# Two of four logits chunks copied out of PSUM by ScalarE, with one VectorE maximum over the copies

### What is the reference?

```python
def _top_p_attention(X, W1, W2, W3):
    q = X @ W1.T @ W2.T
    k = X @ W3.T
    logits = q @ k.T / TAU
    probs = jax.nn.softmax(logits, axis=-1)
    idx = jnp.argsort(-probs, axis=-1)
    sp = jnp.take_along_axis(probs, idx, axis=-1)
    cs = jnp.cumsum(sp, axis=-1)
    keep_sorted = cs - sp < TOP_P
    rows = jnp.arange(probs.shape[0])[:, None]
    mask = jnp.zeros(probs.shape, dtype=bool).at[rows, idx].set(keep_sorted)
    A = probs * mask
    return A / jnp.maximum(A.sum(-1, keepdims=True), 1e-12)
...
for n in range(STEPS):          # STEPS = 2
    A = _top_p_attention(Xa, W1, W2, W3)
    Xf = R @ Xf                 # R: adj plus identity, rows normalised
    Xa = A @ Xa
    Z = Z + Xf @ U1[n].T + Xa @ U2[n].T
```

### What was edited?

For every tile from the fourth of a step on, ScalarE copies chunks 0 and 1 of the logits from PSUM to SBUF, right after it has copied out a transposed tile. VectorE no longer takes these two from PSUM; it runs one operation over their 2048 columns in SBUF, in place, with the maximum. Chunks 2 and 3, and the first three tiles of each step, stay as they were.

```diff
--- before.py
+++ after.py
@@ -100,7 +100,7 @@
         row_inv = sb("row_inv", [P, NT])
         kept_inv = sb("kept_inv", [P, NT])
         kept = sb("kept", [P, NT])
-        chunk_max = sb("chunk_max", [P, NC])
+        chunk_max = sb("chunk_max", [P, 2 * NC])
         neg_max = sb("neg_max", [P, BUFS])
         stat = sb("stat", [P, 6, NT])
         moment = sb("moment", [P, 3 * NT])
@@ -172,6 +172,8 @@
         k_ca_placed = sem("k_ca_placed")
         logits_ready = sem("logits_ready")
         logits_taken = sem("logits_taken")
+        logits_copied = sem("logits_copied")
+        copies_taken = sem("copies_taken")
         max_ready = sem("max_ready")
         exp_ready = sem("exp_ready")
         masked = sem("masked")
@@ -237,6 +239,15 @@
                        [(1, t + late, m) for t in range(NT) for late, m in ((2, 0), (1, 2), (2, 1)) if t + late < NT])
         guess_count = {one: i + 1 for i, one in enumerate(guess_order)}
 
+        def copied(tile, c):
+            return c < 2 and tile % NT >= 3
+
+        def copies_before(tile):
+            return 2 * ((tile // NT) * (NT - 3) + max(0, tile % NT - 3))
+
+        def takes_before(tile):
+            return NC * tile - copies_before(tile)
+
         def passes(step, t):
             return PASSES[0] * t if step == 0 else PASSES[0] * NT + PASSES[1] * t
 
@@ -391,12 +402,20 @@
                                    x_t[n % 2], start=True, stop=True)
                 mm.then_inc(qk_ready, 1)
 
+            def free_of_chunk(n):
+
+                tile, c = n // NC, n % NC
+                if copied(tile, c):
+                    pe.wait_ge(logits_copied, copies_before(tile) + c + 1)
+                else:
+                    pe.wait_ge(logits_taken, takes_before(tile) + c + 1 - (2 if copied(tile, 0) else 0))
+
             def logits_of(step, t, chunks=range(NC)):
 
                 for c in chunks:
                     n = NC * NT * step + NC * t + c
                     if n >= 2:
-                        pe.wait_ge(logits_taken, n - 1)
+                        free_of_chunk(n - 2)
                     for b in range(2):
                         dst = ps_logits[:, c % 2, b * BANK:(b + 1) * BANK]
                         cols = slice((2 * c + b) * BANK, (2 * c + b + 1) * BANK)
@@ -592,6 +611,14 @@
                 act.activation(unused[:], bufs[:, buf, :], ACT.Sign, scale=-1.0, bias=point[:, buf, 3:4],
                                accum_out=raw[:, buf, 2:3]).then_inc(eval_ready, 1)
 
+            def copy_logits(step, t):
+
+                n, buf = NT * step + t, t % BUFS
+                for c in range(2):
+                    act.wait_ge(logits_ready, NC * n + c + 1)
+                    act.activation(bufs[:, buf, c * CHUNK:(c + 1) * CHUNK], ps_logits[:, c % 2, :], ACT.Copy)\
+                        .then_inc(logits_copied, 1)
+
             def take_turned(step, t):
                 base, par = fill_of_turn(step, t), t % 2
                 for f in range(NB):
@@ -668,6 +695,8 @@
                         copy_adj(step, p - 1)
                     if odd and p > 0:
                         copy_att(step, p - 1)
+                    if t + 3 < NT:
+                        copy_logits(step, t + 3)
                     if step == 0 and t + 1 < NT:
                         evaluate(step, t + 1)
                     if t + 2 < NT:
@@ -972,20 +1001,38 @@
             def take(step, t, c):
 
                 n, buf = NT * step + t, t % BUFS
+                col = c if t < 3 else NC + c - 1
                 dve.wait_ge(logits_ready, NC * n + c + 1)
                 if c == 0 and n >= BUFS:
                     last = n - BUFS
                     dve.wait_ge(turn_full, fill_of_turn(last // NT, last % NT) + NB)
+                if c == 2 and t >= 3:
+                    last = n - BUFS
+                    if last >= 0:
+                        dve.wait_ge(turn_full, fill_of_turn(last // NT, last % NT) + NB)
                 if c == 0 and n > 0:
                     dve.wait_ge(max_ready, n)
                 dve.tensor_scalar(bufs[:, buf, c * CHUNK:(c + 1) * CHUNK], ps_logits[:, c % 2, :], 1.0, None,
-                                  ALU.mult, ALU.max, accum_out=chunk_max[:, c:c + 1]).then_inc(logits_taken, 1)
+                                  ALU.mult, ALU.max, accum_out=chunk_max[:, col:col + 1]).then_inc(logits_taken, 1)
+
+            def maximum_of_copies(step, t):
+
+                n, buf = NT * step + t, t % BUFS
+                half = bufs[:, buf, 0:2 * CHUNK]
+                dve.wait_ge(logits_copied, copies_before(n) + 2)
+                dve.wait_ge(max_ready, n)
+                dve.tensor_scalar(half, half, 1.0, None, ALU.mult, ALU.max, accum_out=chunk_max[:, NC:NC + 1])\
+                    .then_inc(copies_taken, 1)
+
+            maxima_with_copies = chunk_max[:, NC:NC + 3]
 
             def maximum(step, t):
                 n, buf = NT * step + t, t % BUFS
-                dve.wait_ge(logits_taken, NC * n + NC)
-                dve.tensor_reduce(neg_max[:, buf:buf + 1], chunk_max[:], AX.X, ALU.max, negate=True)\
-                    .then_inc(max_ready, 1)
+                dve.wait_ge(logits_taken, takes_before(n) + (NC if t < 3 else 2))
+                if t >= 3:
+                    dve.wait_ge(copies_taken, step * (NT - 3) + t - 2)
+                dve.tensor_reduce(neg_max[:, buf:buf + 1], chunk_max[:, 0:NC] if t < 3 else maxima_with_copies, AX.X,
+                                  ALU.max, negate=True).then_inc(max_ready, 1)
 
             assert NC == 4
 
@@ -1113,7 +1160,9 @@
                 ahead = t + 3 < NT
 
                 def take_two(c):
-                    if ahead:
+                    if ahead and c == 0:
+                        maximum_of_copies(step, t + 3)
+                    if ahead and c == 2:
                         take(step, t + 3, c)
                         take(step, t + 3, c + 1)
```

### What does the profiler show before the change?

One profiled execution on the slowest core, in us unless ns is written; L12 is line 12 of the kernel. 1 busy time (PEld: TensorE's weight loads), 2 busy tenths in 40 slices (PEclk: granted clock), 3 DMA queues, 4 the chain that ended last, 5 costly groups with the idle time before them and its releaser, 6 DMA issues.

```text
span 2093.1 us, 27167 instructions
## 1 busy us (share of the span) xinstructions
PE 1674.2 (80%) x8358; PEld 1260.7 (60%) x8476; DVE 1850.1 (88%) x4393; ACT 1420.7 (68%) x1619; POOL 1295.5 (62%) x2395
## 2 busy tenths in 40 slices
PE   2649999959999999999554958945999599999991
PEld 1317777747777777777322746733776477777770
DVE  4869999999999999995648999999999999999967
ACT  2657777748888888883647847844887488887821
POOL 0266566526666666661248867888788888888812
PEclk9869999979999999999966989977999799999995
DMA  4005555525555555555101212211222232222232
GB/s 131 1 1 169 166 172 176 177 93 175 174 175 176 176 176 177 171 169 174 50 1 35 90 46 86 86 52 35 86 86 86 74 94 86 86 86 87 86 109 62
DMA packets 172895, 227.11 MB, mean 109 GB/s; under 512 B 6544, under 2 KB 163664, under 8 KB 168592
## 3 DMA queue, kind: packets, MB, share of 16 engines
q1 hardware_dynamic: 168080, 157.75, 24.4%
q10 hardware_dynamic: 4608, 67.11, 8.8%
HBM read 214.48 MB, written 10.35 MB: 107 GB/s over the span
## 4 chain that ended last, share of the span: by engine, by line
DVE 54%; POOL 20%; issue 10%; PE 8%; ACT 4%; DMA 2%; DVEq 0%; SPq 0%; POOLq 0%; ACTq 0%
DVE small L1023 10%; DVE below L1018 9%; DVE bufs L1153 7%; DVE bufs L981 7%; POOL g L810 3%; DVE small L1037 3%; DVE window L1035 3%; POOL g L812 2%; PE ps_logits L404 2%; PE ps_turn L417 2%; PE ps_adj L441 2%; POOL top_of L856 2%; PE ps_att L428 1%; DVE probs_t L949 1%; DVE below L1105 1%
## 5 line engine op out<-in xcount | busy, mean ns | idle before, releaser
L599 ACT ACTIVATE probs_t<-ps_turn 128x512 f32<-128x512 f32 x512 | 287.8, 596 | 321.7 <-PE ps_turn L417 305.5
L417 PE MATMUL ps_turn<-eye_sb,bufs 128*128 128x128 f32 x2048 | 320.4, 298 | 213.5 <-DVE bufs L1153 165.3
L428 PE MATMUL ps_att<-probs_t,xa 128*128 128x256 f32 x2048 | 452.2, 379 | 2.7 <-ACT probs_t L599 2.7
L428 PEld LDWEIGHTS ps_att<-probs_t,xa 128*128 128x128 f32 x2048 | 388.8, 190 | 61.5 <-ACT probs_t L599 3.7
L417 PEld LDWEIGHTS ps_turn<-eye_sb,bufs 128*128 128x128 f32 x2048 | 231.8, 148 | 308.0 <-DVE bufs L1153 184.2
L1023 DVE MAX8 small<-below 128x8 f32<-128x256 f32 x1056 | 351.5, 411 | 2.2
L1018 DVE SCALAR_TENSOR_TENSOR below<-bufs,top_of 128x4096 f32<-128x4096 f32 x66 | 296.3, 4490 | 44.4 <-POOLq L857 30.3
L981 DVE TENSOR_SCALAR_CACHE_REDUCE bufs<-ps_logits 128x1024 f32<-128x1024 f32 x256 | 302.4, 1212 | 21.4 <-PE ps_logits L404 20.7
L1153 DVE SCALAR_TENSOR_TENSOR bufs<-bufs,tests 128x4096 f32<-128x4096 f32 x64 | 286.7, 4480 | 6.0 <-DVE bad_any L1009 6.0
L567 ACT ACTIVATE bufs<-bufs,neg_max 128x2048 f32<-128x2048 f32 x128 | 254.6, 1993 | 33.7 <-DVE neg_max L987 33.7
L810 POOL TENSOR_SCALAR g<-raw,g,point 128x1 f32<-128x1 f32 x64 | 121.7, 1902 | 201.6 <-ACT point L582 190.2
(11 more groups left out here) (247 smaller groups left out, 2609.2 us busy)
## 6 DMA issues: line engine op xcount, KB each, us to landing
adj_buf<-adj_t SPq DMA_DIRECT2D x256, 512.0 KB, 4.7
xf<-adj ACTq DMA_DIRECT2D x32, 2048.0 KB, 8.0
z_sum<-z_pair SPq DMA_DIRECT2D x31, 128.0 KB, 1.9
xa_next<-fin SPq DMA_DIRECT2D x16, 128.0 KB, 2.2
xf_next<-fin SPq DMA_DIRECT2D x16, 128.0 KB, 2.0
fin<-z_sum SPq DMA_DIRECT2D x16, 128.0 KB, 2.3
out<-xf SPq DMA_DIRECT2D x1, 1920.0 KB, 8.3
u_eye<-u_t SPq DMA_DIRECT2D x2, 64.0 KB, 2.1
```

The lines of the kernel that those rows point to most:

```text
L417: mm = pe.transpose(ps_turn[:, f % 2, j * P:(j + 1) * P], bufs[:, buf, blk * P:(blk + 1) * P], eye_sb[:])
L428: mm = pe.matmul(ps_att[:, 0:2 * P], xa[:, j, :], probs_t[:, j, :], start=(j == 0), stop=(j == NT - 1))
L599: act.activation(probs_t[:, 4 * f:4 * f + 4, par * P:(par + 1) * P], ps_turn[:, f % 2, :].rearrange("p (j i) -> p j i", i=P), ACT.Copy).th ...
```

### How long did it take before?

| what | value |
|---|---|
| median of 3 runs | 2093.89 us (2093.73 to 2094.11) |
| profiled execution, its own time | 2094.93 us |
| span of the profile | 2093.1 us |
| TensorE (PE) busy | 1674.2 us, 80% |
| VectorE (DVE) busy | 1850.1 us, 88% |
| ScalarE (ACT) busy | 1420.7 us, 68% |
| GpSimd (POOL) busy | 1295.5 us, 62% |
| DVE busy, 150 to 950 us (step 0) | 768.13 of 800 us |
| DVE busy, 1180 to 2000 us (step 1) | 777.99 of 820 us |
| chain that ended last, share by engine | DVE 54%, POOL 20%, issue 10%, PE 8%, ACT 4% |

### Faster or slower?

Run time went up by 1.3%.

The kernel after takes 2122.24 us (median of 4 runs, 2118.08 to 2123.76) against 2094.0 us before. The ratio is 1.0131, with a 95% interval of 1.0118 to 1.0145: slower by 28 us, or 25 to 30 us by the interval.

A forecast was written before the change was run, and what follows sets the result against it. The prediction took VectorE to bound both tile loops. From 2094 us it took 8 for the saving on VectorE, added 29 for step 1 and 6 for step 0, and reached 2121 us, range 2085 to 2145.

The forecast's parts named there:

- The way of the loss: Both tile loops: copies delay ScalarE's exponentials, GpSimd's guess comes late, and VectorE waits for it before its next search.
- the sum, 2121 us: Whole kernel: 2094 - 8 + 29 + 6 = 2121 us.
- VectorE bounds the loops, so only its delays count: Both tile loops: VectorE is over 94% busy, so only what shortens or delays it changes the time.
- The saving on VectorE: Each of 58 tiles: one SBUF pass, about 2.2 us, replaces two takes, about 2.3 us; some 8 us saved.
- The delay on ScalarE: One tile of step 1: with the second copy, the exponentials begin near 1526.4 instead of 1523.5, 2.8 us later.
- A late guess is held up through the mask pass: End of a search: a guess 2 us late is held up through the mask; its remaining operations run while VectorE waits.
- 1 us for each of 29 tiles of step 1, 29 us: Loop of step 1: VectorE's waits for the late guess, counted at about half, add 29 us.
- a wait makes room for the next tile: Step 1: a wait in one tile gives the next one room, so about half was counted, 1 us a tile.
- the rival: Guess chain: GpSimd's own order, not ScalarE, times the guess; delay absorbed, 8 us saving remains, 2086 us; chance of faster 0.15.
- 6 us in step 0: Loop of step 0: the guess has more slack, so 6 us added, partly for copies arriving after VectorE wants them.
- VectorE's idle time ahead of the maximum over the copies: Step 0: copies arrive after VectorE wants them; part of the 6 us, with no size of its own.

### Why was the prediction right?

The main cause of the slowdown is the place of the two copies on ScalarE. They stand ahead of the exponentials and tests from which GpSimd works out the guess that VectorE needs to start its next search, and they delay these by 2.7 us (median over the tiles, in either step). With ScalarE held up by the same length at the same place, and VectorE left as it was, the kernel took 2112.94 us against 2092.84, which is 20 of the 28 us. With the copies put behind that work in step 1 alone, VectorE's waits for the guess there fell from 17.0 to 2.0 us and the kernel took 2108.7 us.

The way of the loss was forecast rightly. That the sum, 2121 us, came within 1.3 us of the 2122.24 measured was luck: step 1 was put twice too high, the saving too high as well, and step 0 too low. Point by point:

- **VectorE bounds the loops, so only its delays count: right.** ScalarE's busy time rose from 1420.7 to 1537.2 us, and that did not set the time: a wait on ScalarE with no work at the same place cost 10 us, and with the same copies at a later place in step 1 VectorE waited less for the guess there than before the change (2.0 against 4.4 us).
- **The saving on VectorE, 0.1 to 0.2 us a tile, some 8 us in all: too large.** The two takes of chunks 0 and 1 from PSUM overlapped and filled 2.40 us of a search; the one maximum fills 2.32 us. That is 0.08 us for each of 58 tiles, 4.6 us. And 3 us of it were lost again: the takes of chunks 2 and 3, the first of which now carries one more wait in the program, start 0.03 us later and last 0.02 us longer, 0.05 us a tile. Whether that wait is the cause is not shown. The operation with its maximum ran over SBUF at 2278 ns for 2048 columns, 1.1 ns a column, about the pace as from PSUM (1212 ns for 1024). The plain form without the accumulator took 2294 ns for 4096 columns elsewhere in this kernel, so twice that pace. The Trainium skill, "SBUF — State Buffer", section "Who interferes with whom", lists the form of `tensor_scalar` that writes out its accumulator as outside the two-port modes; the trace agrees, 1.1 against 0.56 ns a column.
- **The delay on ScalarE, 2.8 us from one tile of step 1: right.** The median over the loop was 2.7 us in step 1, and 2.7 us in step 0.
- **A late guess is held up through the mask pass (VectorE's operation over 4096 columns at the end of a search), and its rest runs while VectorE waits for it: right, and seen in the trace.** A GpSimd operation of about 0.3 us took 4.49 us beside a mask pass of 4.48, and VectorE waited 1.38 us for the guess after it. The same page and section of the Trainium skill say that a VectorE instruction with two SBUF inputs contends with a GpSimd instruction that reads SBUF, for ports that are an exclusive lock. The trace agrees in both directions: 4.49 in place of 0.3 us on GpSimd here, and in step 0 a VectorE pass of 4.98 in place of 4.49 us.
- **1 us for each of 29 tiles of step 1, 29 us: twice too much.** VectorE's waits for the guess there grew by 12.6 us (4.4 to 17.0), and the loop by 14.8. Where there was a wait it was often 1.1 to 1.4 us, about as forecast, but only 17 of the 31 searches after the first waited at all, 7 of them before the change too. Some that waited 1.4 us were followed by one with no wait, which fits the forecast that a wait makes room for the next tile; others were followed by one of 1.06 us. In three tiles the wait was the same 0.33 us in both kernels, so that the delay on ScalarE made no difference there: there the rival may hold by which GpSimd's own order times the guess.
- **6 us in step 0: too little, and the reason was only partly there.** The loop grew by 10.7 us. The guess was in time but for the last tile (1.4 us). What the forecast missed is that GpSimd's additions behind the guess (0.73 us each) came late as well and ran into VectorE's full passes, which then took up to 5.0 in place of 4.5 us. This was 4.8 us in all, and 4.9 us with ScalarE held up alone: it is the other half of the mechanism, and no term of the sum had it. VectorE's idle time ahead of the maximum over the copies, which the forecast named, was 3.4 us in this loop, and another 0.8 us in step 1.
- **What is left.** ScalarE's delay alone gives 20 of the 28 us, and the two loops grew by 25.5 us. On VectorE this is 14.0 us of waits for the guess, 4.8 us of stretched passes, 4.3 us of idle time ahead of the maximum over the copies, and 2.3 us ahead of the small operation that joins the maxima of a tile; what the change saved on VectorE is less than 2 us net, and a few tenths here and there make up for most of it. The 2.3 us are mostly three stalls of about 1 us where there was one before; for two of them the profile shows nothing that was waited for, and their cause stays open. The other 2 to 3 us lie outside the loops, where the traces of this case differ by up to 6.6 us though hardly anything was changed there.

The rival by which GpSimd alone times the guess and the kernel comes out at 2086 us is refuted by the hold-up of ScalarE alone, which cost 20 us. The stated range, 2085 to 2145 us, was wide enough to take in this rival too.

### What carries over to other kernels?

An engine with idle time is not free to take on work at any place: ask what stands behind that place in its queue, and how long before the bounding engine needs it the result is there. Here the margin was 0.2 us in the tile shown, readable as the gap between the start of the last operation of the guess and the start of the pass that holds GpSimd up, while ScalarE was idle for a third of the span. Before a pass is moved off the bounding engine, compare what the replacing operation takes with what the old ones take as they overlap: 2.32 against 2.40 us was never worth a copy. And look at what the engine behind does next: here nearly half the loss of step 0, 4.8 of 10.7 us, came from an addition that has nothing to do with the guess.

### What was not expected of the hardware?

A GpSimd addition that reads SBUF and starts just ahead of a full VectorE pass with two SBUF inputs lengthens the pass by up to two thirds of its own time: 0.73 us of addition, started 0.03 us earlier, made 4.49 us into 4.98. Started 0.37 us earlier, as in several tiles with the two passes on ScalarE alone, it made 4.64. The profile counts this as busy time of VectorE and as no wait, so it is found only by comparing the mean of an unchanged operation (4480 to 4525 ns) between two traces.

On ScalarE a wait with no work behind it cost nearly as much as two passes of 1.06 us at the same place (some 10 against 14 us, with intervals that overlap; the delays were 1.9 and 2.0 us): the loop answered to when ScalarE went on, not to what it did.
